# The next graph's opening projections moved into the tail of the step before, the buffers of heads 0 and 1 exchanged

### Which function is being tuned?

```python
x = _layernorm(x + _L0(x, adj))   # softmax attention of one head; ctx = softmax(q k^T) v
x = _layernorm(x + _L1(x, adj))   # agg = (adj / row sums) @ x; leaky(agg @ W1^T + b1)
x = _layernorm(x + _L2(x, adj))   # graph attention of 4 heads:
    # e[i,j,h] = leaky(s_i[i,h] + s_j[j,h]), masked by adj, softmax over i,
    # out[j] = sum_i alpha[i,j] * Wh[i]
x = _layernorm(x + _L3(x, adj))   # A1 = adj + I; d = rsqrt(row sums of A1)
    # ((A1 * d_i * d_j) @ x) @ B
```

### What does the change do?

The order of the ring's users is written down once for all graphs instead of by kind of step. `xT`, `q` and `v` of graph g+1 are made in the tail of step g: `xT` between `agg1` and `agg3`, `q` before the second half of `out3`, `v` behind it; with them go the casts on VectorE and the first four tiles of `maskb` on ScalarE. `x2T` goes through the bank `Z` instead of a ring slot. Heads 0 and 1 exchange their buffers, so that the buffer into which the older adjacency is turned is free after head 0's sums and not after head 1's; head 3's matrices, which take over the other one, then wait for head 1's sums instead of head 0's. GpSimd makes the degrees before the diagonal and no longer after the two norms of layer 2, adds the diagonal in two pieces, and gives the normalisation of `x3` to ScalarE (`centre`). In the last step the adjacency is turned at its beginning, into the other adjacency buffer.

```diff
-        adjT_of_older = cmat[:, 1, :, :]
-        C_OF = [cmat[:, 0, :, :], cmat[:, 1, :, :], maskb[:, :, :], cmat[:, 0, :, :]]
+        OLDER_T = {"full": cmat[:, 1, :, :], "last": adjs[NB % 2][:, :, :]}
+        C_OF = [cmat[:, 1, :, :], cmat[:, 0, :, :], maskb[:, :, :], cmat[:, 0, :, :]]
...
# SyncE, turn_older
-                sp.wait_ge(full["c"], o.count(2 * H, 4))
+                if kind == "last":
+                    sp.wait_ge(c_made, o.count(H * T))
+                    sp.wait_ge(full["mask"], o.count(2))
+                    sp.wait_ge(turned_older, o.count(16 * 6))
+                    sp.wait_ge(turned_last, o.count(16 * 2))
+                else:
+                    sp.wait_ge(full["c"], o.count(2 * H, 2))
...
# GpSimd
+            def add_diagonal(kind, g):
+                for n, (turned_, at, blocks) in enumerate(((turned_older, 0, 6), (turned_last, 6, 2))):
+                    pool.wait_ge(turned_, g.count(16 * blocks, 16 * blocks))
+                    diagonal = diagonal_blocks(OLDER_T[kind], at, blocks)
+                    pool.tensor_tensor(diagonal, diagonal, ident16[:, :].unsqueeze(1).broadcast_to([P, blocks, P]),
+                                       ALU.add).then_inc(diag_added, 1)
...
                 if kind != "last":
                     rstd_of(0, g)
+                    degree_of(g)
                 if kind != "first":
-                    add_diagonal(o)
+                    if kind == "full":
+                        add_diagonal(kind, o)
                     rstd_of(2, o)
...
-                if kind != "last":
-                    degree_of(g)
-                if kind != "first":
-                    for k in range(2):
-                        pool.wait_ge(split3, o.count(6, 3 * k + 1))
-                        norm_apply(2, o, x3, k)
...
# ScalarE
+            def centre(o, k):
+
+                act.wait_ge(shift_made, o.count(2, k + 1))
+                act.wait_ge(split3, o.count(6, 3 * k + 1))
+                for t in range(4 * k, 4 * k + 4):
+                    ins = act.activation(x3[:, t, :], x3[:, t, :], ACT.Identity, bias=shift[:, t:t + 1],
+                                         scale=rstd[:, 2, t:t + 1])
+                ins.then_inc(normed[2], 1)
...
                     widen(kind, g, "agg1", range(T))
+                    widen(kind, o, "agg3", [0])
                     take_sums("agg1", g, agg1T, [0])
-                    widen(kind, o, "agg3", [0])
+                    widen(kind, o, "agg3", [1, 2])
                     take_sums("agg1", g, agg1T, [1])
-                    widen(kind, o, "agg3", range(1, T))
+                    widen(kind, o, "agg3", [3])
+                    if following.base < NB:
+                        take_group(kind, following, "xT", 0)
+                    widen(kind, o, "agg3", range(4, T))
                 else:
                     widen(kind, o, "agg3", range(T))
-                take_sums("agg3", o, agg3T)
+                for k in range(2):
+                    centre(o, k)
+                    take_sums("agg3", o, agg3T, [k])
+                if kind == "full" and following.base < NB:
+                    make_maskb(following, [0])
+                    take_group(kind, following, "q", 0)
+                    make_maskb(following, [1])
+                    take_group(kind, following, "v", 0)
+                    make_maskb(following, [2, 3])
...
# VectorE
                     elif h == 3:
-                        dve.wait_ge(full["c"], o.count(2 * H, 2))
+                        dve.wait_ge(full["c"], o.count(2 * H, 4))
...
+                following = Graph(g.base + 1)
+                more = following.base < NB
+                if more:
+                    cast_x(following)
                 for k in range(2):
                     layer1_out(kind, g, k)
                     norm_stats(1, g, x2, k)
-                final = g.base == NB - 1
-                if kind == "full" and not final:
-
+                if kind == "full" and more:
                     layer3_out(kind, o, 0)
+                norm_apply(1, g, x2, 0)
+                if more:
+                    cast_q(following)
+                if kind == "full" and more:
                     layer3_out(kind, o, 1)
-                norm_apply(1, g, x2, 0)
                 norm_apply(1, g, x2, 1)
...
# TensorE, layer3
+                following = Graph(g.base + 1)
+                if following.base < NB:
+                    project(kind, following, "q")
+                times_weights(o, "agg3", "out3", agg3T, b3_s, 1)
+                if following.base < NB:
+                    project(kind, following, "v")
...
# TensorE, step
                 if kind != "last":
                     layer1(kind, g)
+                    if following.base < NB:
+                        project(kind, following, "xT")
```

More of the change, by code:

```diff
@@ L88, in gnn_kernel, with groups_of, of @@
     sj_dram = nc.dram_tensor("sj_rows", (H, N), F32).ap()
[L92 to L107, removed]
+    def groups_of(n):
+        def of(graph, *names):
+            return [(name, graph, k) for name, k in names] if 0 <= graph < NB else []
+        seq = []
+        if n == 0:
+            seq += of(0, ("xT", 0), ("q", 0), ("v", 0)) + of(0, *[("s", t) for t in range(5)])
+        elif n < NB:
+            seq += of(n, ("s", 0), ("s", 1), ("s", 2)) + of(n - 1, ("wh", 0)) + of(n, ("s", 3)) \
+                + of(n - 1, ("wh", 1), ("sj", 0)) + of(n, ("s", 4))
+        else:
+            seq += of(n - 1, ("wh", 0), ("wh", 1), ("sj", 0))
+        for t in range(T):
+            seq += of(n, ("st", t))
+            if t < 3:
+                seq += of(n, ("s", 5 + t))
+        masks, c = [("mask", 0), ("mask", 1)], [("c", h) for h in range(H)]
+        seq += of(n - 1, *(masks + c if n < NB else c[:1] + masks + c[1:]))
+        seq += of(n, ("out1", 0)) + of(n + 1, ("xT", 0)) + of(n, ("out1", 1)) + of(n - 1, ("out3", 0)) \
+            + of(n + 1, ("q", 0)) + of(n - 1, ("out3", 1)) + of(n + 1, ("v", 0))
+        return seq
+    SEQ = [group for n in range(NB + 1) for group in groups_of(n)]
+    PLACE = {group: n for n, group in enumerate(SEQ)}
+    assert len(PLACE) == len(SEQ)
     every_tile = [(h, t) for h in range(H) for t in range(T)]
@@ L123, in gnn_kernel @@
     PACE = [0, 2, 2, 2, 2, 2, 2, 2]
-    MASKS_BEHIND = {"xT": [0], "q": [1, 2], "v": [3]}
     SLOTS = 3
-    assert len(ORDER["full"]) % SLOTS == 0
-    SHIFT = {"first": -len(ORDER["first"]) % SLOTS, "full": 0, "last": 0}
-    OLDER = ("x2T", "wh", "sj", "mask", "c", "out3")
     ctx = ExitStack()
@@ L158, in values_in @@
                 .rearrange("p (t h c) -> p t h c", h=H, c=VW)
-        VALS = {"full": values_in(cmat[:, 1, :, :]), "last": values_in(adjs[NB % 2][:, :, :])}
+        VALS = {"full": values_in(cmat[:, 0, :, :]), "last": None}
         probs = sb("probs", [P, 2, 2, 512], F32)
@@ L167, in gnn_kernel @@
         x3 = sb("x3", [P, T, D], F32)
+        VALS["last"] = sharing("vals_last", [P, T, H, VW], F32)
         parts1 = sharing("parts1", [P, 2, T, D], F32R)
@@ L403, in step @@
                     turn_adj(g)
+                if kind == "last":
+                    turn_older(kind, o)
                 if kind != "first":
@@ L621, in take_group @@
                 elif name == "q":
-                    if kind == "first":
+                    if g.base == 0:
                         take_query_weights()
@@ L661, in exp_tile @@
                     act.wait_ge(probs_used, g.count(T, n - 1))
-                act.activation(probs[:, n % 2, :, :], slot(kind, "st", n)[:, :, :], ACT.Exp).then_inc(read["st"], 1)
+                act.activation(probs[:, n % 2, :, :], slot("st", g, n)[:, :, :], ACT.Exp).then_inc(read["st"], 1)
             def step(kind, g):
                 o = g.before()
[L666 to L669, removed]
+                if kind == "first":
+                    for name in ("xT", "q", "v"):
+                        take_group(kind, g, name, 0)
+                else:
+                    for name, k in (("x2T", 0), ("wh", 0), ("wh", 1), ("sj", 0)):
+                        take_group(kind, o, name, k)
                 if kind == "full" and g.base > 1:
@@ L691, in step @@
                     take_sums("agg1", g, agg1T)
-                    make_maskb(Graph(1), range(4, T))
+                    for n, name in enumerate(("xT", "q", "v")):
+                        take_group(kind, following, name, 0)
+                        make_maskb(following, ([4], [5], [6, 7])[n])
                     return
@@ L886, in combine @@
                 n = outs(h, k)
-                sums = by_tile(slot(kind, "c", h))[:, ts, :]
+                sums = by_tile(slot("c", o, h))[:, ts, :]
                 if n == 0:
@@ L992, in last_heads, with cast_x, cast_q @@
                 split_x3(o, 1)
+            def cast_x(g):
+                dve.wait_ge(read["xT"], g.count(1, 1))
+                dve.tensor_copy(xb, xT[:, :]).then_inc(xb_made, 1)
+            def cast_q(g):
```

(97 more changed lines are left out.)

109 lines of the change are left out of this document (48 added, 61 removed).

### What did one profiled run look like?

One profiled execution on the slowest core, in us unless ns is written; L12 is line 12 of the kernel. 1 busy time (PEld: TensorE's weight loads), 2 busy tenths in 40 slices (PEclk: granted clock), 3 DMA queues, 4 the chain that ended last, 5 costly groups with the idle time before them and its releaser, 6 DMA issues.

```text
span 954.7 us, 25283 instructions
## 1 busy us (share of the span) xinstructions
PE 837.2 (88%) x10841; PEld 681.5 (71%) x10856; DVE 730.2 (76%) x1635; ACT 588.1 (62%) x668; POOL 327.5 (34%) x335
## 2 busy tenths in 40 slices
PE   5988999799997999989997999979999799964874
PEld 3664799557985689747895579856797478952873
DVE  4438877788868898689877788678887898765975
ACT  1664685667765776567756667657765678545503
POOL 2022511724044520716117250354206161064504
PEclk9998999999999999999999999999999999986997
DMA  9723117921178124660268211781237602600270
GB/s 185 129 63 64 52 47 91 154 69 45 55 104 154 46 83 69 115 133 6 90 92 158 64 45 47 103 164 46 67 69 127 137 6 68 91 0 23 68 91 22
DMA packets 166463, 77.39 MB, mean 81 GB/s; under 512 B 136624, under 2 KB 154160, under 8 KB 166352
## 3 DMA queue, kind: packets, MB, share of 16 engines
q1 hardware_dynamic: 156864, 58.48, 31.7%
q0 software_dynamic: 8448, 16.78, 10.0%
q10 hardware_dynamic: 1040, 0.52, 0.2%
HBM read 54.66 MB, written 4.33 MB: 62 GB/s over the span
## 4 chain that ended last, share of the span: by engine, by line
PE 29%; issue 27%; DVE 24%; POOL 9%; ACT 7%; DVEq 0%; POOLq 0%; ACTq 0%
PE ring L1202 8%; PE Z L1224 7%; DVE x L847 5%; DVE cmat L811 3%; POOL rstd L472 3%; PE ring L1256 3%; ACT steps L655 2%; PE ring L1200 2%; DVE meanvar L840 2%; DVE ring L756 2%; ACT maskb L592 2%; DVE x L928 2%; POOL cmat L527 2%; DVE x L933 2%; DVE x L931 2%
## 5 line engine op out<-in xcount | busy, mean ns | idle before, releaser
L655 ACT ACTIVATE steps<-sjrow,steepsi 128x1024 bf16<-128x1024 f32 x248 | 266.7, 1138 | 87.8 <-DVE cmat L811 66.2
L811 DVE TENSOR_TENSOR cmat<-steps,adj 128x1024 f16<-128x1024 bf16 x180 | 152.9, 893 | 20.0 <-ACT steps L655 18.0
L1256 PE MATMUL ring<-vparts,cmat 128*128 128x66 bf16 x4416 | 143.7, 194 | 16.8 <-DVE vparts L956 7.7
L1256 PEld LDWEIGHTS ring<-vparts,cmat 128*128 128x128 f16 x4416 | 141.3, 98 | 18.1 <-issue 7.9
L1224 PEld LDWEIGHTS Z<-vv,probs 128*128 128x128 f32 x1024 | 123.6, 192 | 31.6 <-issue 17.2
L1202 PE MATMUL ring<-qT,xT 128*128 128x512 f32 x256 | 139.5, 627 | 0.0
L1224 PE MATMUL Z<-vv,probs 128*128 128x129 f32 x1024 | 125.0, 275 | 9.0 <-ACT probs L662 9.0
L662 ACT ACTIVATE probs<-ring 128x1024 f32<-128x1024 f32 x64 | 65.1, 1017 | 63.7 <-PE ring L1202 63.7
L756 DVE CUSTOM_DVE_ANT_0 ring<-ring,maskb 128x1024 f32<-128x1024 f32 x64 | 78.4, 1228 | 31.7 <-PE ring L1140 19.1
L527 POOL TENSOR_TENSOR cmat<-cmat,ident 128x1024 f16<-128x1024 f16 x8 | 17.1, 2142 | 238.4 <-DMA cmat<-adj 238.4
L1237 PE MATMUL ring<-vparts,adj 128*128 128x132 bf16 x1536 | 94.0, 222 | 0.9 <-POOL vparts L507 0.9
(11 more groups left out here) (126 smaller groups left out, 1373.7 us busy)
## 6 DMA issues: line engine op xcount, KB each, us to landing
adj<-in_adj_dram POOLq DMA_DIRECT2D x16, 1024.0 KB, 13.0
sjrow<-sj_rows SPq DMA_DIRECT2D x31, 512.0 KB, 4.0
out_dram<-x SPq DMA_DIRECT2D x16, 256.0 KB, 2.4
x<-in_x_dram SPq DMA_DIRECT2D x7, 512.0 KB, 4.1
adjT<-adj SPq DMA_TRANSPOSE x64, 3.5
cmat<-adj SPq DMA_TRANSPOSE x64, 4.4
x<-in_x_dram ACTq DMA_DIRECT2D x1, 512.0 KB, 4.2
small<-in_a_dram SPq DMA_DIRECT2D x1, 128.0 KB, 9.5
```

Of the source, the lines that this page charges most:

```text
L655: act.activation(steps[:, n % STEPS, :], sjrow[:, h % 2, :], ACT.Relu, bias=steepsi[:, t, h:h + 1], scale=STEEP).then_inc(step_made, 1)
L811: dve.tensor_tensor(c_of[:, t, :], steps[:, n % STEPS, :], adjs[o.parity][:, t, :], ALU.min)\
L1256: last = pe.matmul(s[:, jt, 0:VW], c_of[:, t, jt * P:(jt + 1) * P], vparts[:, t, h, part, :], start=t == 0 and part == 0, stop=t == T - 1 ...
```

### How long did it take before?

| what | value |
|---|---|
| time, median of 3 runs | 960.63 us (956.34 to 961.43) |
| the profiled execution's own time | 956.48 us |
| span in the trace | 954.7 us, 25283 instructions |
| granted TensorE clock, mean | 0.963 of full speed |
| TensorE (PE) busy | 837.2 us, 88% |
| VectorE (DVE) busy | 730.2 us, 76% |
| ScalarE (ACT) busy | 588.1 us, 62% |
| GpSimd (POOL) busy | 327.5 us, 34% |
| 64 copies of probabilities, mean (ACT L662) | 1017 ns |
| 248 step tiles, mean (ACT L655) | 1138 ns |
| 180 tiles of head matrices, mean (DVE L811) | 893 ns |

### What did the forecast say?

TensorE was taken to set the pace up to the head sums, GpSimd then VectorE at each full step's end. Gains of 33, 2 and 4 us made about 39 of 960.63, giving 922 us, range 906 to 943.

### Faster or slower?

New time over old: 0.9407, so faster.

The changed kernel takes 903.39 us (median of 4 runs, 901.58 to 904.98) against 961.03 us of the kernel before (median of 4 runs): a ratio of 0.9407, 95% interval 0.9373 to 0.9440. It is faster by 57.6 us, where 39 us were forecast; the time lies 2.6 us under the range.

A forecast was written before the change was run, and what follows sets the result against it.

The forecast's parts named there:

- TensorE idles at the boundary because GpSimd and then VectorE decide: End of a full step: GpSimd, then VectorE, sets the pace; TensorE works 7.05 and idles 5.35 of 12.40 us.
- 5.5 us from each of six boundaries: Boundaries between full steps: each estimated to give back 5.5 us, 33 us in all.
- The change leaves the stretch from the scores to the head sums alone: From scores to head sums: TensorE sets the pace and the change leaves this stretch alone, so no gain was counted.
- 4 us from the last step and the one before it: Last step and the one before: 4 us gained, since the adjacency's turning leads the norms there too.
- 2 us from the first boundary: First boundary between steps: an estimated gain of 2 us.
- The sooner turning takes both waits off the chain: Step's end: adjacency turned about 6 us earlier, so both GpSimd waits leave the chain, 7.3 us of VectorE idling.
- in place near 605: Step's end: time in us by which the diagonal would be in place after the sooner turning.
- layer 2's statistics slipped: Head 3's matrices wait for head 1's sums, so combining of heads and layer 2's norms slip about 2 us.
- Head 3's later matrices stall TensorE: Head sums: TensorE may miss part of its head 3 start; part of the slower case, near 971 us, slower given 0.07.
- The rival, ScalarE holding up layer 3: Layer 3: ScalarE's added work, with head 3's stall, loses 1.5 us net a step, near 971 us; slower given 0.07.
- the cast of `xT`: Step's tail: VectorE may stand about 1 to 2 us here, as ScalarE copies `xT` between widenings.

### Why was the prediction right in direction and too small?

The main cause of the measured gain is that each full step's tail no longer runs at the pace of GpSimd's and VectorE's queues: from the end of layer 3's aggregation to the next step's first bound TensorE took 4.97 us instead of 10.97. Two moves carry this, shown by undoing each alone in the changed kernel (903.39 us): with the degrees put back behind layer 2's norms on GpSimd it took 925.15 us, with the next graph's `xT`, `q` and `v` put back to the start of the next step 920.08 us. A third move lies elsewhere, in the scores: with one tile of head 0's matrix put back behind the final norm of graph g-2 it took 913.38 us. As shares of the time before these are 2.5, 1.8 and 1.2% (0.9654, 0.9588 and 0.9525 less 0.9407), 5.5 of the 5.9% in all. The rest is near what the last step gives, where TensorE waits 5.24 us instead of 10.24 before the last aggregation (0.5%); that was read from the traces and not run by itself. Each share is what is lost when that move alone is undone, so it holds what the move owes to the others.

The step of the prediction that failed is the one that put the stretch from the scores to the head sums at nothing. The two traces differ by 54.2 us (the medians by 57.6), and the amounts by stretch below are from them.

- **"TensorE idles at the boundary because GpSimd and then VectorE decide": right.** From the end of layer 3's aggregation to the next step's first bound TensorE took 10.97 us on average before and 4.97 after, with the same number of matmuls in both traces.
- **"5.5 us from each of six boundaries": right in size, partly by luck.** By the starts in the traces the six steps that end in such a boundary became 43.6 us shorter together (666.7 to 623.1). Without the 1.77 us of the score stretch in five of them that is 34.8 us, 5.8 each, against 33 forecast. But the forecast built its 5.5 us on the sooner turning and gave the moved `xT`, `q` and `v` no price; by the runs the degrees (3.1 us of a boundary) and these three (3.2 us) make it up, and the turning nothing.
- **"The change leaves the stretch from the scores to the head sums alone": wrong, and the larger half of the miss of 18.6 us.** A single moved line takes the final norm of graph g-2 (3.87 us on VectorE) from in front of a tile that frees a buffer for ScalarE, which owes TensorE the last copy of the probabilities. The stretch from the first scores to the mask sums fell from 37.02 to 35.25 us in each of six steps, 10.6 us; putting the line back cost 10.0 us. The full diff had the line, and TensorE's wait of 1.50 us for ScalarE stood in the timeline before; the prediction read neither.
- **"4 us from the last step and the one before it": mis-sized.** This part became 10.2 us shorter (205.2 to 195.0 us from the last full step's first bound to the end). 1.77 us of it is the same moved line, 5.0 us the wait before the last aggregation; the rest was not separated.
- **"2 us from the first boundary": too much.** It gave 0.4 us (82.78 to 82.42 us).
- **"The sooner turning takes both waits off the chain": wrong about the cause.** VectorE's two waits of 4.08 and 3.26 us did vanish, but the buffers' exchange wasn't what paid. With the exchange undone the kernel took 902.48 us, the same; in its slowest step VectorE waited 3.34 us for the norm factors again, but TensorE no longer lost 0.50 us a step in the head sums. Put alone into the kernel before, the exchange gave 5.7 us (0.9942, 0.9920 to 0.9963), and VectorE still waited 3.47 us for the degrees: what takes that wait off the chain is their own move ahead of the diagonal. Two readings were off besides. The diagonal "in place near 605" is by the forecast's rows where it would start; with its 2.15 us it ends near 607. And layer 2's statistics slipped by 3 us against `agg1`, not 2.
- **"Head 3's later matrices stall TensorE": not so.** VectorE had the last of them ready before TensorE came to them, if by little (0.05 us in step 5). The 0.50 us a step that the head sums lost are halts at places where the program has no wait; they come nearly always with the exchange, and their cause stays open.
- **The rival, ScalarE holding up layer 3: did not come.** Layer 3's aggregation took 9.41 us instead of 9.98, although ScalarE's busy time rose from 588.1 to 613.1 us. Nor did VectorE stand at the cast of `xT`, for which the forecast allowed 1 to 2 us.
- **TensorE's clock: left out by the forecast.** In two steps of the kernel before the granted clock fell to the lower level in the opening, which took 9.5 us instead of 8.0; the changed kernel kept the full clock through all full steps but the first. That is about 3 us of the gain in these two traces.

How the parts depend on each other was shown in one case: the early degrees alone in the kernel before gave 14.6 us (944.56 against 959.19), less than the 21.8 us that they are worth in the changed kernel. Of the 21.8 us, 5.0 are two openings at a lower clock in the trace with the degrees put back. And with the degrees early in the kernel before, GpSimd's normalisation of `x3` moved from beside layer 1's output, which it held up by about 1.4 us, to beside VectorE's split, which took 3.51 us instead of 1.12 for four tiles. In the changed kernel that normalisation is on ScalarE. What its move is worth by itself was not run, nor were the diagonal in two pieces and `x2T` through the bank `Z`; the other settings that could make the difference (the openings, the sooner turning) were not separated from it.

### What carries over to other kernels?

When a late engine queues work in program order, look first for an operation whose inputs are long ready but which stands behind a wait: moving the degrees ahead of a wait for a DMA was worth 21.8 us in the changed kernel, while hurrying the DMA itself was worth nothing there (14.6 and 5.7 us, each put alone into the kernel before). Read every moved line of a diff against the waits in the trace, also in a stretch where TensorE is busy: a 1.5 us wait repeated in six steps made 10 us. And before moving work on GpSimd, see what VectorE will be doing beside it.

### What did the runs show of the hardware that was not expected?

VectorE slows much more beside GpSimd than the busy shares suggest. Four fp32 tiles of 128x128 took 3.51 us beside GpSimd's DMA issue and two normalising operations, and 1.12 us for the same line alone. The changed kernel still has such a meeting at the end of each full step but the last; from its timeline:

```profile
597.59 3.16 DVE L882 TENSOR_SCALAR x<-x,meanvar,rstd 128x128 f32<-128x128 f32 x4
598.06 2.35 POOL L466 TENSOR_TENSOR x<-x,bv_s 128x1024 f32<-128x1024 f32 x1
...
602.31 1.10 DVE L882 TENSOR_SCALAR x<-x,meanvar,rstd 128x128 f32<-128x128 f32 x4
```

The first four tiles of this norm run beside GpSimd's bias addition and take 3.16 us, the other four 1.10 us. The first four stand just ahead of the cast of `q` (600.67), for which TensorE's first bound waits.

TensorE's granted clock fell at some of the boundaries where TensorE takes long, and not at others. With the degrees put back (8.08 us from `agg3` to the next first bound) it fell in two of the steps 2 to 7, whose openings ran at a mean of 0.70 and took 11.5 us instead of 9.0. With the openings put back (8.18 us) it didn't fall in these steps, nor in the changed kernel (4.97 us). The traces don't show what decides it.
